# Perceiver layer on one core: causal scores in 32-row strips, the bound check at pair 13, a looped side path, and a new order of the end phase

## The chip, the cores and the metric

The kernel runs on one core of one Trainium2 chip. The metric is the device time of one execution in microseconds. The names of the engines are those of the profile: PE is TensorE with its matmuls, PEld its weight loads, DVE is VectorE, ACT is ScalarE, POOL is GpSimd and SP is SyncE, which here issues nearly all DMAs.

## The reference

Four sequences of 128 tokens with 128 channels pass through three blocks: a cross-attention to 2048 context rows per sequence, a mixed block (a gated recurrence, a causal attention, a gated feed-forward), and eight dense experts of which each token keeps two.

```python
x = x + xattn(layernorm(x), ctx)            # 16 heads of 8, 128 queries x 2048 keys, 4 sequences
h = layernorm(x)
h = h + min_gru(rmsnorm(h, w_mix))          # three 128x128 products, a scan over 128 tokens
h = h + causal_attn(rmsnorm(h, w_attn))     # 16 heads of 8, 128 x 128 scores, causal
h = h + glu_ffn(rmsnorm(h, w_ffn))          # 128 -> 512 (twice) -> 128
x = x + h
n = layernorm(x)                            # then 8 experts 128 -> 512 -> 128, all computed,
x = x + sum over the top 2 of softmax(n @ Wr) of  w_e * (relu(n @ W1[e]) @ W2[e])
```

## The kernel before

**The main loop** goes over the four sequences b, which the texts here call batches 0 to 3, and within one over 16 pairs j of score tiles. A pair is: two tiles of cross-attention scores (`scores`, line L1064, eight matmuls of 256 columns, with the keys as three 16-row terms and a row of ones in a tile `kx` of 49 rows, twice, at partitions 0 and 64), two exps of 128x1024 on ACT (L503), and the values (`values`, L1078, 16 matmuls with 9 weight columns) of the pair before. The score tiles have two PSUM buffers, so PE is at most two tiles ahead of ACT. Keys of head group g stand in `kx[:, par, g, :]`; pair 4g is the first to read group g.

**Beside the pairs** PE prepares the next batch (`ahead`, its steps placed at the pairs in `PREPARE`): two steps of queries (L1007), four of values (L999), four of keys (L992) and the sum of a score bound (L1012). DVE takes the key products out of PSUM as a high part `khi` and a low part `klo`, and when the fourth is done SP copies them in 24 DMAs, six for each group, into `kx`; the semaphores `k_rep[g]` count them.

**The check** (`shift`) comes at the head of each batch. PE and DVE load the word `fast` that DVE worked out from the bound, and branch: where no score can exceed 30 in magnitude the exps need no shift, else a side path finds the row maxima first. The profiled execution never runs the side path; its code is written out there, 64 score matmuls and 16 small ones.

**The tail** is everything after the cross-attention, in two halves: half a is batches 0 and 1, half b is batches 2 and 3. Its steps are Python generators, one for each engine. Steps of half a are placed beside the pairs of batches 2 and 3 by the lists `TAIL_PE` and `TAIL_ACT` and by the counts `SHIFT_DVE`, `SAVE_DVE`, `BESIDE_DVE` and `BESIDE_POOL`. What is left of half a, all of half b and the experts of both halves come after the loop, in the **end phase**; there the lists `PLACES_*` and `EXPERTS_*` are sort keys, by which `in_common_order` merges the streams of an engine. Every engine runs its own program in order.

**The causal attention** of a half has eight steps st, one for each sequence and group of four heads. The queries are spread into `qblk`, 16 copies of the 128-row query tile for each sequence, each masked to the 8 rows of one head by `headsel` (L314, DVE for the first sequence, POOL for the second). A step is one fp32 matmul of 128 rows by 512 columns (L1230), an exp of 128x512 (ACT L532), a causal mask on POOL (L468), and two steps later four matmuls with the values (L1241). A check of its own (`fast2`) chooses between this and a side path; half a loads the word at each step, half b once. `qblk` of half a lies in the memory of `khi`, which the key copies of batch 3 read, so DVE and POOL wait for all of `k_rep` before they write it; on DVE the wait stands ahead of `fast2`:

```python
starts = [region("khi"), region("kx", 1)]
qblk = place_half("qblk", [P, HB, H, T], starts)
...
if a == 0:
    for g in range(G):
        dve.wait_ge(k_rep[g], K_REP * B)
dve.wait_ge(bound2_sums[a], 1)
```

The expert weights `w1` are split on DVE into a high and a low part (L862, L863), in the tail of half a ahead of the first copy of its causal output; `w1` and `w2` are loaded when all scores of batch 2 are done, behind the key copies of batch 3 on SP.

## Time and profile before

| | us |
|---|---|
| three runs | 318.46, 325.09, 326.22 |
| their median | 325.09 |
| profiled execution | 316.3 |
| its span, first to last instruction | 314.6 |
| PE busy | 276.0 (88%) |
| ACT busy | 170.7 (54%) |
| DVE busy | 138.6 (44%) |
| POOL busy | 39.5 (13%) |

The span is what the trace covers; 1.7 us of the profiled time lie around it. An engine's busy time counts its instructions and not its loads of words, branches or DMA issues. "issue" in a list of waits is time in which an engine waited for nothing that the profile shows. The granted TensorE clock, as a mean over the span, is 0.945 of full speed.

### The profile page before, as it was taken

What the parts mean: (1) busy time and instruction counts of PE and PEld (TensorE: products, weight loads), DVE (VectorE), ACT (ScalarE), POOL (GpSimd) and SP (SyncE); (2) the same over time, 40 slices, a digit from 0 to 9 for tenths busy, and PEclk for the clock granted to TensorE, in tenths of its full rate; (3) what the DMA queues carried; (4) which work ended last, traced back from release to release, by engine and by line L of the source; (5) the groups of instructions that cost most, each with busy time, mean ns of one, the idle gap of its engine ahead of it and who ended that gap; (6) DMA issues with size and microseconds to landing.
All of it is one profiled execution on the core that took longest, in us unless ns stands there. A gap on an engine that the chain in (4) does not pass through costs nothing.

```text
span 314.6 us, 8452 instructions
## 1 busy us (share of the span) xinstructions
PE 276.0 (88%) x3603; PEld 205.5 (65%) x3603; DVE 138.6 (44%) x352; ACT 170.7 (54%) x242; POOL 39.5 (13%) x60
## 2 busy tenths in 40 slices
PE   7968999959999979999862499999889899989995
PEld 2646875647865758866651144777688726988994
DVE  5672437204347007375510880234477732665121
ACT  1334667973678945767771075886445243324440
POOL 3500001000000000000000773000010552000000
PEclk9975999997999969999996599999999999999999
DMA  6389891888601988101999940000000000000000
GB/s 165 51 180 163 113 244 46 102 148 121 141 2 15 129 131 119 19 3 19 128 140 123 358 179 2 2 2 2 3 2 1 0 5 2 1 2 17 2 0 17
DMA packets 5682, 22.79 MB, mean 72 GB/s; under 512 B 2355, under 2 KB 2964, under 8 KB 3540
## 3 DMA queue, kind: packets, MB, share of 16 engines
q1 hardware_dynamic: 5542, 21.96, 37.8%
q8 instruction: 34, 0.56, 0.7%
q10 hardware_dynamic: 96, 0.20, 0.3%
q14 instruction: 10, 0.08, 0.1%
HBM read 9.17 MB, written 0.26 MB: 30 GB/s over the span
## 4 chain that ended last, share of the span: by engine, by line
PE 71%; SPq 7%; DVE 6%; issue 6%; ACT 5%; DMA 3%; POOL 0%; DVEq 0%; ACTq 0%
PE ps L1078 15%; PE ps L1064 12%; PE ps L1319 9%; SPq L325 7%; PE ps L1230 6%; PE ps L992 5%; ACT probs L503 5%; PE ps L999 4%; PE ps L1007 3%; PE ps L1266 2%; PE ps L1297 2%; DMA ctxT<-in_ctx 2%; PE ps L1299 2%; PE ps L1298 2%; PE ps L1241 2%
## 5 line engine op out<-in xcount | busy, mean ns | idle before, releaser
L503 ACT ACTIVATE probs<-ps 128x1024 f32<-128x1024 f32 x128 | 123.6, 1023 | 53.2 <-PE ps L1064 52.3
L1078 PE MATMUL ps<-probs,vx 128*9 128x128 f32 x2048 | 71.6, 280 | 3.0 <-issue 2.7
L1064 PE MATMUL ps<-qx,kx 49*128 49x256 f32 x512 | 53.6, 321 | 10.7 <-issue 5.5
L1078 PEld LDWEIGHTS ps<-probs,vx 128*9 128x9 f32 x2048 | 50.5, 92 | 14.1 <-issue 4.1
L1064 PEld LDWEIGHTS ps<-qx,kx 49*128 49x128 f32 x512 | 37.4, 195 | 32.7 <-issue 17.3
L558 ACT ACTIVATE hid<-ps 128x256 f32<-128x256 f32 x64 | 22.7, 383 | 20.6 <-PE ps L1299 20.6
L1319 PE MATMUL ps<-w,hid 128*128 128x128 f32 x256 | 32.2, 276 | 1.8 <-DVE y L944 1.7
L1319 PEld LDWEIGHTS ps<-w,hid 128*128 128x128 f32 x256 | 30.2, 192 | 2.5 <-issue 2.5
L444 POOL TENSOR_TENSOR rstd<-rstd,neg_half 128x2 f32<-128x2 f32 (+1 forms) x8 | 6.2, 776 | 162.7 <-DVE rstd L789 89.9
L1297 PE MATMUL ps<-tThi,w1hi 128*128 128x256 f32 x64 | 19.7, 308 | 1.0 <-ACT hid L558 0.4
L944 DVE SCALAR_TENSOR_TENSOR y<-ps,gates,y 128x128 f32<-128x128 f32 x32 | 9.7, 345 | 22.3 <-PE ps L1319 22.3
L1230 PE MATMUL ps<-qblk_a,kT_a 128*128 128x512 f32 x16 | 10.5, 759 | 9.2 <-issue 9.2
L992 PE MATMUL ps<-ctxT,wkv 97*128 97x512 f32 x32 | 17.3, 634 | 1.4 <-DMA ctxT<-in_ctx 1.4
L1298 PE MATMUL ps<-tTlo,w1hi 128*128 128x256 f32 x64 | 18.0, 281 | 0.0
L1299 PE MATMUL ps<-tThi,w1lo 128*128 128x256 f32 x64 | 17.9, 280 | 0.0
L999 PE MATMUL ps<-wkv,ctxT 97*128 97x128 f32 x128 | 17.6, 285 | 0.0
L999 PEld LDWEIGHTS ps<-wkv,ctxT 97*128 97x128 f32 x128 | 15.3, 191 | 2.6 <-issue 2.6
L667 DVE COPY vx<-ps 128x512 f32<-128x512 f32 x12 | 8.3, 691 | 19.0 <-PE ps L999 19.0
L738 DVE COPY po_sb<-ps 128x512 f32<-128x512 f32 x4 | 2.8, 688 | 26.4 <-PE ps L1078 26.4
L532 ACT ACTIVATE e_a<-ps 128x512 f32<-128x512 f32 x8 | 4.8, 597 | 16.6 <-PE ps L1230 16.6
L660 DVE CAST khi<-ps 128x512 fp32r<-128x512 f32 x12 | 8.3, 691 | 12.3 <-PE ps L992 11.5
L1297 PEld LDWEIGHTS ps<-tThi,w1hi 128*128 128x128 f32 x64 | 12.1, 188 | 1.8 <-issue 0.9
(207 smaller groups left out, 315.5 us busy)
## 6 DMA issues: line engine op xcount, KB each, us to landing
kx<-khi SPq DMA_DIRECT2D x60, 128.0 KB, 4.7
w<-in_w SPq DMA_DIRECT2D x2, 2048.0 KB, 12.2
kx<-klo SPq DMA_DIRECT2D x30, 128.0 KB, 4.4
ctxT<-in_ctx SPq DMA_DIRECT2D x4, 768.0 KB, 7.4
wa<-in_wa SPq DMA_DIRECT2D x1, 960.0 KB, 8.0
kx<-khi SPq DMA_DIRECT2D x6, 64.0 KB, 2.5
xb<-in_x SPq DMA_DIRECT2D x1, 256.0 KB, 2.7
wout<-in_wout SPq DMA_DIRECT2D x1, 256.0 KB, 7.8
```

Of the source, the lines that this page charges most:

```text
L325: engine.dma_start(kx[HR * p + at:HR * p + at + PW, par, g, cols].bitcast(F32), (khi if part == "hi" else klo)[rows, cols].bitcast(F32)).t ...
L503: nc.scalar.activation(probs[:, m % NBUF_P, :].rearrange("p (a n) -> p a n", a=2), score_buf(m), ACT.Exp).then_inc(probs_ready, 1)
L558: nc.scalar.activation(hid[:, e % 2, c, :], bank(HID_BANKS[c], W), ACT.Relu).then_inc(hid_ready[a], 1)
L992: mm(bank(out), wkv[0:DC + 1, 0:D], ctxT[0:DC + 1, par, c * CW:(c + 1) * CW], start=True, stop=True).then_inc(k_proj, 1)
L999: last = mm(ps[:, out, bass.ts(t, P)], ctxT[0:DC + 1, par, k * P:(k + 1) * P], wkv[0:DC + 1, D:2 * D], start=True, stop=True)
L1064: last = mm(ps[:, 2 * (m % 2) + p, bass.ts(n, 2 * T)], kx[rows, par, g, k:k + P], qx[rows, b, g, :, :].rearrange("p i q -> p (i q)"), star ...
L1078: last = mm(ps[32 * i:32 * i + VW, PO + par, bass.ts(g, T)], vx[:, par, 2 * t + n, GH * g + i, :], probs[:, m % NBUF_P, bass.ts(4 * (i // ...
L1230: mm(bank(out), keys, queries, start=True, stop=True).then_inc(s2_ready[a], 1)
L1297: mm(bank(HID_BANKS[c], W), hi, tThi[:, W * a:W * a + W], start=True, stop=False)
L1298: mm(bank(HID_BANKS[c], W), hi, tTlo[:, W * a:W * a + W], start=False, stop=False)
L1299: mm(bank(HID_BANKS[c], W), lo, tThi[:, W * a:W * a + W], start=False, stop=True).then_inc(hid_out[a], 1)
L1319: last = mm(ps[:, OUT, bass.ts(b, D)], hid[:, e % 2, c, bass.ts(b, T)], w2[:, e, c, :], start=(c == 0), stop=(c == FC - 1))
```

## The change

Six edits, of which the first carries most of the others.

**Causal scores.** `qblk` holds four copies instead of 16 for each sequence: copy i keeps the rows of head i of every group (`ranksel`), and a group's matmul reads only its 32 rows of keys and queries. A step now takes two groups, with one matmul of 32 rows by 512 columns each, into two PSUM banks, so there are four steps in a half instead of eight; the exp and the mask of a step are 128x1024. DVE alone spreads the queries, in two instructions. `qblk` lies in the memory of `po_sb` and not of `khi`, and the wait for `k_rep` moves to the tile `tThi` in the end phase, which still lies there. The word `fast2` is loaded once in each half.

**Causal values** of a step follow one `yield` after the scores of the next, with stages of their own.

**The check** of batch b + 1 comes at pair 13 of batch b, the sum of its bound at pair 10 instead of 11. In batch 0 the first two score tiles are issued ahead of the check, and the exps are let go after it.

**The side path** of the check is a loop over groups and heads with eight matmuls in its body.

**The split of `w1`** is done in halves, each behind a copy of the causal output.

**The end phase**: half a's feed-forward leaves batch 3, and the lists are new.

```diff
-ST = HB * G
+ST = HB * G // 2
...
-        starts = [region("khi"), region("kx", 1)]
-        qblk = place_half("qblk", [P, HB, H, T], starts)
+        starts = [region("po_sb"), region("po_sb", 1)]
+        qblk = place_half("qblk", [P, HB, GH, T], starts)
...
-        PREPARE = (0, 1, 2, 3, 4, 5, 6, 7, 8, 9, 11)
+        PREPARE, CHECK = (0, 1, 2, 3, 4, 5, 6, 7, 8, 9, 10), 13
...
+        TAIL_PE = [NT * 2 + 2 * j for j in (1, 2, 4, 7, 8, 11, 13, 14, 15)] + [
+            NT * 3 + 2 * j for j in (1, 3, 4, 5, 6, 7, 8, 9, 11, 12, 13, 15)]
...
+        EXPERTS_B = [59.5 + 0.8 * n for n in range(4 * E)]
...
-                pool.wait_ge(qk_saved[a], 2)
-                if a == 0:
-                    for g in range(G):
-                        pool.wait_ge(k_rep[g], K_REP * B)
-                for g in range(G):
-                    causal_q_group(pool, a, 1, g).then_inc(qblk_pool[a], 1)
-                    pool.wait_ge(qblk_pool[a], g + 1)
-                yield
...
                     act.wait_ge(s2_ready[a], st + 1)
-                    nc.scalar.activation(e2[a][b][:, GH * g:GH * g + GH, :].rearrange("p i q -> p (i q)"),
-                                         bank((BY, BZ)[st % 2]), ACT.Exp).then_inc(e2_exp[a], 1)
+                    nc.scalar.activation(e2[a][b][:, 2 * GH * pair:2 * GH * pair + 2 * GH, :].rearrange("p i q -> p (i q)"),
+                                         ps[:, BY:BY + 2, :].rearrange("p n q -> p (n q)"), ACT.Exp).then_inc(e2_exp[a], 1)
...
-                if a == 0:
-                    for g in range(G):
-                        dve.wait_ge(k_rep[g], K_REP * B)
+                for b in range(HB):
+                    dve.tensor_tensor(qblk[a][:, b, :, :], qT2[a][:, bass.ts(b, T)].unsqueeze(1).broadcast_to([P, GH, T]),
+                                      ranksel[:, :].unsqueeze(2).broadcast_to([P, GH, T]),
+                                      ALU.mult).then_inc(qblk_ready[a], 1)
                 dve.wait_ge(bound2_sums[a], 1)
...
-                    link(dve.tensor_copy(w1hi[:, :, :], w1[:, :, :]))
...
+                save_attention(0)
                 if a == 0:
                     dve.wait_ge(in_w1, 16)
-                causal_shifts(range(G + 2))
-                save_attention(0)
-                causal_shifts(range(G + 2, ST))
+                    split_w1(0)
+                yield
+                causal_shifts((ST - 1,))
                 yield
                 save_attention(1)
+                if a == 0:
+                    split_w1(E // 2)
...
-            def shift(b, par):
+            def shift(b, par, issued):
...
                 with pe.If(safe >= 1):
+                    if b == 0:
+                        pe.wait_ge(scores_early, 2)
+                        pe.sem_inc(scores_ready, 2)
...
+                    with pe.Fori(0, G) as g:
+                        with pe.Fori(0, 2) as i:
+                            pe.wait_ge(q_staged, 2 * g + i + (2 * G * b + 1))
...
+                    groups = [(n, slice(GD * (2 * pair + n), GD * (2 * pair + n) + GD)) for n in range(2)]
...
+                    def causal(n, rows, start):
+                        return mm(bank(BY + n), kT2[a][rows, bass.ts(b, T)],
+                                  qblk[a][rows, b, :, :].rearrange("p i q -> p (i q)"), start=start, stop=True,
+                                  skip_group_check=True)
...
-                        mm(bank(out), keys, queries, start=True, stop=True).then_inc(s2_ready[a], 1)
+                        for n, rows in groups:
+                            last = causal(n, rows, True)
+                        last.then_inc(s2_ready[a], 1)
...
-                for st in range(ST):
+                causal_scores(0)
+                yield
+                for st in range(1, ST):
                     causal_scores(st)
-                    if st >= 2:
-                        causal_values(st - 2)
                     yield
-                for st in (ST - 2, ST - 1):
-                    causal_values(st)
+                    causal_values(st - 1)
                     yield
...
+            for m in range(2):
+                scores(0, 0, m, signal=scores_early)
+            shift(0, 0, 0)
...
-                    if j == 0 and b >= 1:
-                        shift(b, b % 2)
...
+                    if b + 1 < B and j == CHECK:
+                        shift(b + 1, 1 - b % 2, NT * b + 2 * j + 2)
```

Three places show how instructions move. The first is PE's program at the seam from batch 2 to batch 3: the check (`TENSOR_LOAD fast` and its branches), the written-out side path, then pair 0 of batch 3 with the bound of the causal check (L1190).

```order
L1019 TENSOR_LOAD fast
L1019 ISA x2
L1020 COMPARE_AND_BRANCH
L1020 UNCONDITIONAL_BRANCH
L1037 MATMUL ps<-kx,qx 128x512 x64
L1043 MATMUL ps<-ident,rowmax 1x128 x16
L1023 UNCONDITIONAL_BRANCH
L1064 MATMUL ps<-qx,kx 128x256 x8
L1078 MATMUL ps<-probs,vx 9x128 x16
L1190 MATMUL ps<-headsel,bound 1x16
```

After, the same check follows pair 13 of batch 2, and this is the end of its looped side path with what comes behind it: a transpose of half a, pair 14, and half a's query, key and value products.

```order
L1059 REGISTER_ALU
L1059 COMPARE_AND_BRANCH
L1073 MATMUL ps<-ident_r,rowmax 128x128 x16
L1050 UNCONDITIONAL_BRANCH
L1182 MATMUL ps<-ident,t_83 128x128 x2
L1097 MATMUL ps<-qx,kx 128x256 x8
L1111 MATMUL ps<-probs,vx 9x128 x16
L1217 MATMUL ps<-tT,wa 128x256
L1218 MATMUL ps<-tT,wa 128x256
L1220 MATMUL ps<-wa,tT 128x128 x2
```

So the seam itself holds no check any more, and the branch jumps over 8 and 16 matmuls where it jumped over 64 and 16.

The second is DVE's program from the causal values of half a to the split of `w1`, with the waits of each instruction; `maxsum` and `fast` are the causal check.

```order
L827 COPY v_a<-ps 128x32x8 [waits qkv_out_a]
L833 TENSOR_REDUCE maxsum_100<-ps 1x1 [waits k_rep3,k_rep2,bound2_sums_a,k_rep1,k_rep0]
L834 TENSOR_SCALAR fast_101<-maxsum_100 1x1 [waits dve_step]
L314 TENSOR_TENSOR qblk_a<-qT_a,headsel 128x512 [waits fast2_ready_a]
L314 TENSOR_TENSOR qblk_a<-qT_a,headsel 128x512 x3
L840 TENSOR_LOAD fast_101
L840 ISA x2
L738 COPY po_sb<-ps 128x512 [waits probs_used]
L862 CAST w1hi<-w_146 128x4096 [waits in_w1]
L863 TENSOR_TENSOR w1lo<-w_146,w1hi 128x4096 [waits dve_step]
```

The same stretch after:

```order
L835 COPY v_a<-ps 128x32x8 [waits qkv_out_a]
L838 TENSOR_TENSOR qblk_a<-qT_a,ranksel 128x512 x2
L842 TENSOR_REDUCE maxsum_103<-ps 1x1 [waits bound2_sums_a]
L843 TENSOR_SCALAR fast_104<-maxsum_103 1x1 [waits dve_step]
L847 TENSOR_LOAD fast_104 [waits fast2_ready_a]
L847 ISA x2
L746 COPY po_sb<-ps 128x512 [waits probs_used]
```

The wait for the key copies is gone from it, the queries are spread ahead of the check, and the split of `w1` has moved behind the first copy of the causal output.

The third is PE's program at the start of the end phase: half b's transposes, output product and first norm among half a's last steps, then the first expert (L1297).

```order
L1129 MATMUL ps<-ident,po_sb 128x128 x8
L1147 MATMUL ps<-ident,t 128x128 x2
L1135 MATMUL ps<-ident,oN_b 128x128 x2
L1140 MATMUL ps<-wx,oT_b 128x128 x2
L1284 MATMUL ps<-wr,tT 128x8 x2
L1297 MATMUL ps<-tThi,w1hi 128x256
L1298 MATMUL ps<-tTlo,w1hi 128x256
L1299 MATMUL ps<-tThi,w1lo 128x256
```

After, the four steps of half a's feed-forward (L1317) come first, each with a step of half b behind it, and this follows them:

```order
L1317 MATMUL ps<-tT,wa 128x256 x2
L1324 MATMUL ps<-wout,hT_a 128x128 x8
L1182 MATMUL ps<-ident,t_83 128x128 x2
L1201 MATMUL ps<-tT,wa 128x256
L1202 MATMUL ps<-tT,wa 128x256
L1203 MATMUL ps<-tT,wa 128x256
```

Half a's last norm, its router product and only then the first expert stand behind these: the feed-forward of half a and the recurrence of half b now precede the experts.

## Rows read from the trace of the kernel before

**Rows 1.** Busy time by stretch: start:end, length, then busy us (instructions) of PE, PEld, DVE, ACT, POOL, granted clock, DMA share, GB/s.

```profile
162.10:225.70 63.60, 51.05 (x802) 33.16 (x802) 23.98 (x44) 37.32 (x45) 16.39 (x14) 0.89 0.33 89
225.70:230.50 4.80, 3.00 (x20) 2.32 (x21) 3.03 (x10) 0.37 (x1) 0.00 (x0) 1.00 0.00 0
230.50:284.10 53.60, 50.21 (x380) 40.07 (x380) 31.80 (x107) 20.18 (x51) 13.14 (x16) 1.00 0.01 2
284.10:314.60 30.50, 26.33 (x224) 25.81 (x224) 7.79 (x35) 11.29 (x33) 0.00 (x0) 0.99 0.03 9
```

**Rows 2.** PE's waits, longest first: us in total, times, longest.

```profile
PE ps L1230 <- issue: 9.9, 6, 8.0
PE ps L1064 <- issue: 5.5, 3, 2.5
```

**Rows 3.** Timeline around the causal attention of half a: start, length, instruction, [idle before].

```profile
174.35 0.16 DVE L833 TENSOR_REDUCE maxsum<-ps 1x1 f32<-1x16 f32 x1 [12.16 <-DMA kx<-khi]
...
174.72 5.47 DVE L314 TENSOR_TENSOR qblk_a<-qT_a,headsel 128x512 f32<-128x512 f32 x4
177.04 3.78 PE L1230 MATMUL ps<-qblk_a,kT_a 128*128 128x512 f32 x4 [7.96 <-issue]
...
180.89 2.29 DVE L862 CAST w1hi<-w 128x4096 fp32r<-128x4096 f32 x1
...
183.22 4.73 DVE L863 TENSOR_TENSOR w1lo<-w,w1hi 128x4096 fp32r<-128x4096 f32 x1
```

**Rows 4.** Timeline of PE at the seams into batches 1, 2 and 3.

```profile
67.23 0.74 PE L1064 MATMUL ps<-qx,kx 49*128 49x256 f32 x8 [1.12 <-ACT probs L503]
...
71.39 0.87 PE L1078 MATMUL ps<-probs,vx 128*9 128x128 f32 x10 [2.66 <-issue]
...
72.19 2.08 PE L1007 MATMUL ps<-tT,wqb 128*128 128x128 f32 x8
...
76.21 1.16 PE L1007 MATMUL ps<-tT,wqb 128*128 128x128 f32 x8
...
112.88 1.22 PE L1064 MATMUL ps<-qx,kx 49*128 49x256 f32 x8 [1.58 <-issue]
...
162.10 0.74 PE L1064 MATMUL ps<-qx,kx 49*128 49x256 f32 x8 [1.51 <-ACT probs L503]
...
166.76 0.50 PE L1064 MATMUL ps<-qx,kx 49*128 49x256 f32 x4 [2.47 <-issue]
...
167.19 1.89 PE L1078 MATMUL ps<-probs,vx 128*9 128x128 f32 x32
```

**Rows 5.** The chain that ended last, pieces of it: start, length, what.

```profile
80.12 0.67 PE ps L1064 x8
80.78 0.99 PE ps L1078 x32
...
187.34 0.32 issue
187.66 1.13 PE ps L1230 x2
188.78 0.34 PE ps L1241 x8
...
211.46 1.92 PE ps L1266 x8
...
218.63 1.09 PE ps L1273 x8
```

**Rows 6.** Timeline: start of batch 0, the bound of batch 2, half a's split tokens.

```profile
24.64 1.22 PE L1064 MATMUL ps<-qx,kx 49*128 49x256 f32 x8 [1.41 <-issue]
25.53 1.94 ACT L503 ACTIVATE probs<-ps 128x1024 f32<-128x1024 f32 x2 [6.18 <-PE ps L1064]
...
101.49 0.22 DVE L676 SCALAR_TENSOR_TENSOR bound<-kabs,vec,qabs 128x1 f32<-128x1 f32 x1
...
228.96 0.43 DVE L906 TENSOR_TENSOR tTlo<-tT,tThi 128x256 fp32r<-128x256 f32 x1
```

More of the change, by code:

```diff
@@ L904, in tail @@
                 dve.wait_ge(normed_saved[a], 4)
+                if a == 0:
+                    for g in range(G):
+                        dve.wait_ge(k_rep[g], K_REP * B)
                 link(dve.tensor_copy(tThi[:, mine], tT[:, mine]))
@@ L1209, in causal_scores @@
                     with pe.If(safe2[0] < 1):
-                        mm(masks, ident_bf[:, :], mask_bf[:, :].unsqueeze(1).broadcast_to([P, GH, T]), start=True,
-                           stop=False, skip_group_check=True)
-                        for i in range(GH):
-                            last = mm(ps[:, out, bass.ts(i, T)], qblk[a][:, b, GH * g + i, :], kT2[a][:, bass.ts(b, T)],
-                                      start=False, stop=True, skip_group_check=True)
+                        for n, rows in groups:
+                            mm(masks(n), ident_bf[:, :], mask_bf[:, :].unsqueeze(1).broadcast_to([P, GH, T]), start=True,
+                               stop=False, skip_group_check=True)
+                            for i in range(GH):
+                                last = mm(ps[:, BY + n, bass.ts(i, T)], qblk[a][rows, b, i, :], kT2[a][rows, bass.ts(b, T)],
+                                          start=False, stop=True, skip_group_check=True)
@@ L1216, in causal_scores @@
                         last.then_inc(max2_scores[a], 1)
                         pe.wait_ge(rowmax2_ready[a], st + 1)
-                        for i in range(GH):
-                            last = mm(ps[0:1, out, bass.ts(i, T)], rmax2[:, st % 2, i:i + 1], ident[:, :], start=True,
-                                      stop=True, skip_group_check=True)
+                        for h in range(2 * GH):
+                            last = mm(ps[:, BY + h // GH, bass.ts(h % GH, T)], rmax2[:, h:h + 1].broadcast_to([P, P]),
+                                      ident_r[:, :],
+                                      start=True, stop=True, skip_group_check=True)
@@ L1228, in causal_scores @@
-                        mm(bank(out), keys, queries, start=False, stop=True, skip_group_check=True).then_inc(s2_ready[a], 1)
+                        for n, rows in groups:
+                            h = 2 * GH * pair + GH * n
+                            row = slice(rows.start, rows.start + 1)
+                            mm(bank(BY + n), ones2[row, :], e2[a][b][row, h:h + GH, :].rearrange("p i q -> p (i q)"),
+                               start=True, stop=False, skip_group_check=True)
+                            mm(masks(n), ident_bf[:, :], maskT_bf[:, :].unsqueeze(1).broadcast_to([P, GH, T]), start=False,
+                               stop=False, skip_group_check=True)
+                            last = causal(n, rows, False)
@@ L1229, in causal_scores @@
+                        last.then_inc(s2_ready[a], 1)
                     with pe.Else():
-                        mm(bank(out), keys, queries, start=True, stop=True).then_inc(s2_ready[a], 1)
+                        for n, rows in groups:
+                            last = causal(n, rows, True)
+                        last.then_inc(s2_ready[a], 1)
                 def causal_values(st):
-                    b, g = st // G, st % G
+                    b, pair = st // 2, st % 2
                     pe.wait_ge(e2_ready[a], st + 1)
@@ L1236, in causal_values @@
                         pe.wait_ge(po_saved, (HB + 1, B)[a] + 2)
[L1237 removed]
+                    if st == 2:
                         pe.wait_ge(po2_saved[a], 1)
[L1239 to L1243 removed]
+                    for g in (2 * pair, 2 * pair + 1):
+                        for i in range(GH):
+                            h = GH * g + i
+                            last = mm(ps[32 * i:32 * i + VW, BX, bass.ts(g, T)], v2[a][:, b, h, :], e2[a][b][:, h, :],
+                                      start=True, stop=True, skip_group_check=True)
+                    if pair == 1:
                         last.then_inc(po2_out[a], 1)
```

188 lines of the change are left out of this document (103 added, 85 removed).

## The prediction

> **What bounds the kernel now.** I cut the span at the seams first [rows 1]. The end phase, from 225.7 to 314.6, holds 79.5 us of PE work (3.0 + 50.2 + 26.3) in 88.9 us: PE is the bound there. Batch 3, from 162.1 to 225.7, holds 51.1 us in 63.6, at a granted clock of 0.89 as a mean; here PE waits. The list of PE's waits [rows 2] says for what: 9.9 us ahead of the causal scores, 8.0 of them at once, and 5.5 us in three waits ahead of cross-attention scores. The timeline names the first [rows 3]: DVE sits idle for 12.16 us until the last key copy lands at 174.35, only then works out the causal check and `qblk`, and PE, with the check behind it, starts at 177.04 after 7.96 us. At the seams between batches the timeline shows five stops [rows 4]: 1.12, 1.58 and 1.51 us at the check itself (two of them put down to an exp), and 2.66 and 2.47 us a little behind it, in the middle of a group of matmuls. After the longer ones work runs at half rate: eight query matmuls take 2.08 us at 72.19 and 1.16 at 76.21, a pair's values 1.89 at 167.19. Elsewhere a pair with nothing beside it costs PE 0.67 + 0.99 = 1.66 us [rows 5], and its two exps 1.94 [rows 6]; with a tail step beside it PE is the longer of the two.
>
> **The change part by part.** All terms are against the profiled execution, 316.3 us with a span of 314.6.
>
> *Start.* The first two tiles' scores (1.22 us at half rate) now stand ahead of the check and the 1.41 us that it costs there, so the first exp at 25.53 [rows 6] comes about that much earlier: **-1.0**, bounds -1.4 and 0, the latter if the check ends no sooner than now.
>
> *The check at pair 13, its path as a loop.* At the seams into batches 1 and 2 go: 1.12 + 2.66 us of waiting, with 0.6 on the ten values at 71.39 and 0.9 on the queries at 72.19; then 1.58, with 0.5 on the scores at 112.88 and as much on values and queries as the third seam's 0.9 and the first's 0.9 [rows 4, 5]. That is 9.2 us, and the third check's 1.5. Back come three checks at pair 13, where PE stands still for as long; behind it are queued the next scores, and ACT has two exps, 1.94 us, to live on while PE does 0.99 of values and the check, so most of each 1.3 us counts: +3.9. The bound's sum at pair 10 waits for DVE, whose bound of batch 2 ended at 101.71 [rows 6], about a microsecond after PE would get there; behind that wait stand the next scores: 0.6 of it three times, +1.8. Net 9.2 + 1.5 - 3.9 - 1.8 = 5.0: **-5**. The 2.66 and 2.47 are the part I cannot see moved: they follow a jump over 80 matmuls while the key copies fill the DMA engines, and pair 13 of batches 1 and 2 lies in the same copies. If they and the half rate come again at pair 13, the term is +2; if even the checks hide, -9. I take a value in the middle, nearer to the gain, as the jump is now over 24.
>
> The Trainium skill, "Runtime: NRT & Kernel Launch", section "Instruction fetch mechanics", says that code streams in sequentially in 16 KiB blocks and that a taken branch whose target is not in the current two of them has to wait for a DMA. By that rule the short jump would find its target and the term would be -9; the rows show only that two of the four checks are followed by such a stop.
>
> *Batch 3.* The wait goes, since `qblk` no longer lies under the copies: -8.0. What is late next is pair 4's group of keys and so on to pair 12, which comes some 25 us behind pair 0 at 162.1, while the last copy lands at 174.3 [rows 3]: nothing. Causal scores at half rate go, 3.78 for two steps against 2 x 1.13: -1.5 [rows 3, 5]. The 2.47 with the 0.9 of slow values go as at the other seams: -3.3. Eight causal steps of 1.13 + 0.34 + 0.32 (scores, values, the gap at the branch) become four of 1.13 + 2 x 0.34 + 0.32, if the two 32-row matmuls run beside each other: 14.3 - 8.5, **-5.8**; if one after the other, 4 x 1.13 less of it, -1.3. No row has a 32-row matmul; the nearest is the cross-attention's eight of 256 columns on two 64-row strips, 0.67 us where 8 x 256 columns at 2.4 GHz make 0.85, and the values' four column strips do better: 32 records of 128 columns, 4096 in all, take 0.99 us [rows 5], where one after the other would take 1.7. I take the overlap. The feed-forward leaves: 2 x 1.92 + 2 x 1.09, -6.0. Together -24.6. Against it, four pairs now carry nothing, and there the exps' 1.94 rules and not 1.66: +1.1. Batch 3 becomes 63.6 - 23.5 = 40.1 us, over ACT's own sum of 16 x 1.94 and four exps at 1.0: **-23.5**, bounds -25 and -15 (no overlap, and the stops of the seam return).
>
> On DVE the split of `w1` now stands behind the first causal output and ahead of the second. It waits for the load that let it start at 180.89, and a half costs (2.29 + 4.73) / 2 = 3.5 us [rows 3]. Pair 6 comes at about 177, so DVE may stand from there to 184; queued behind it is the copy of the second output, which PE gives out only at pair 9, then the second half and the normalisation, which PE wants at pair 12. I cost it at nothing; without that cover it is up to 3.5. The two spreads of `qblk`, the wider exp and mask and POOL's lost work lie beside PE work.
>
> The skill speaks against the strips in one place: "TensorEngine Tiling (Array Packing)", "Key Properties", says that a change of the tiling mode drains the engine. The chain shows no time between scores in two row strips and values in four column strips [rows 5]: 80.12 + 0.67 is 80.79, and the values start at 80.78. If instead all that the eight scores take beyond half of 0.85 were drains, 0.24 each, two switches in each of eight steps would make 3.8 us, and the sum -21.
>
> *End phase.* The feed-forward comes in: +6.0. Half b's causal steps save (1.13 + 0.34) x 8 - (1.13 + 0.68) x 4 = 4.5: -4.5. The start grows longer: from the first feed-forward matmul at 211.46 to the split tokens at 229.4 half a needed 18 us [rows 5, 6], with three whole pairs, 5 us, between them; without these some 13 to 16 us, against 4.8 before the first expert now [rows 1]. PE work in there is 6.0 + 3.0 and the recurrence's few matmuls, some 11 us, so PE idles 3 to 5 us instead of 1.8: +3. Sum **+4.5**, bounds +1 (the later idles shrink as the causal chain has more expert work between its steps) and +9 (idles of this length brought half rate at the seams).
>
> Sum: -1 - 5 - 23.5 + 4.5 = **-25 us**: a profiled time near 291.3.
>
> **The rivals.** (1) *The strips do not overlap*: +4.5 in batch 3 and as much in the end phase, -16, 300. Against it stand the two rows of strips above. (2) *The stops move with the check*: +7, -18, 298. For it: the copies are under way at pair 13 too; against it: the shorter jump. (3) *A new wait in batch 3* in place of the copies, on DVE's split or on the spread: what is saved of the 8.0 and of the rate after it is lost again, -12 to -15, 303. Against it: DVE has 24 us of work in 63.6 [rows 1]. (4) *Slower*: the new start of the end phase idles, PE drops to 1.2 GHz and stays there. Its 79.5 + 1.5 us of work would cost as much again; the gain is gone once 25 us of work run at half rate. At 31 us that is 2% slower, 323. For it: each stop of 2.47 or more was followed by half rate [rows 4]; against it: at the first seam it was over within 5 us.
> (5) *The change does less than it says*: should PE still come to the causal scores only after the copies, the sum keeps the feed-forward's move and the causal steps: about -12, 304.
>
> **How the numbers follow.** Forecast 0.63, rival (1) 0.11, (2) 0.13, (3) 0.05, (4) 0.03, (5) 0.05. The median of before, 325.09, lies 8.8 us over the profiled execution and the fastest run, 318.46, 2.2 over it. Less 25 they give 300, 291 and 293; I say 295. The range reaches from the best ends of the terms that I hold possible together (-1.4 - 9 - 24 + 2.5, so 284, and 282 for a little more) to rivals (1) to (3) on the median's level, 309. Within 2%, 6.5 us, is about what a measurement cannot tell from no change. Faster by more than that: forecast, (1), (2) and most of (3) and (5), with 0.02 off for what I have not seen: 0.91; slower: 0.03; the rest 0.06.
>
> **What would show it.** After: causal scores of half a start at pair 1 with no wait of over 2 us; two L1244 groups of a step together take near 1.1 us, not 2.2; batch 3 lasts 38 to 43 us; query matmuls at the heads of batches 1 and 2 take 1.1 and not 2.1; the first expert comes 13 to 17 us after the last values, and from there to the end some 78 us. The forecast is wrong if stops of 2.5 us stand at pair 13, if batch 3 is over 48 us, or if the end phase is over 98.

## The result, and the profile after

The changed kernel takes 299.86 us, median of four runs (296.87 to 303.81), where 295 was predicted with a range of 282 to 309. Its ratio to the kernel before on the same chip is 0.937 [0.923, 0.951]; a second measurement, on another occasion, gave 0.950 [0.944, 0.956]. Both ratios take the faster executions of each kernel alone, since some of either run a few per cent longer at a lower granted clock. The profiled execution took 300.58 us with a span of 298.5, so 16.1 us of span went where the terms made 25.

Stages are cut where they were cut before. In the rows by stretch (columns as in [rows 1]) batch 3 comes first, then the end phase in three pieces:

```profile
158.21:202.19 43.98, 38.76 (x769) 27.10 (x769) 13.48 (x25) 35.10 (x38) 5.27 (x5) 1.00 0.49 131
202.19:212.70 10.51, 8.57 (x49) 6.57 (x48) 8.16 (x28) 1.91 (x5) 1.01 (x1) 1.00 0.01 2
212.70:226.40 13.70, 9.96 (x38) 8.85 (x39) 9.02 (x44) 4.00 (x11) 1.39 (x2) 0.50 0.00 1
226.40:298.50 72.10, 66.81 (x572) 60.56 (x571) 26.97 (x96) 27.31 (x70) 5.76 (x6) 1.00 0.02 5
```

Batch 3 went from 63.60 us [rows 1] to 43.98. TensorE (PE) is busy for 38.8 of them, 12.3 less than before, and idle for 5.2 in place of 12.5. The end phase went from 88.90 us (4.80 + 53.60 + 30.50 in [rows 1]) to 96.31, and one piece of it, 13.7 us long, ran at a granted clock of 0.50, which is 1.2 GHz. Up to the head of batch 3 the gain is 162.10 - 158.21 = 3.9 us. So: -3.9, -19.6, +7.4.

The timeline of PE has these rows at its stops and behind them, up to the end of batch 3 (start, length, instruction, idle before it):

```profile
57.04 0.20 PE L1036 MATMUL ps<-headsel,bound 128*1 128x16 f32 x2 [0.98 <-DVE bound L672]
...
64.72 0.73 PE L1097 MATMUL ps<-qx,kx 49*128 49x256 f32 x8 [1.30 <-ACT probs L495]
...
70.58 1.16 PE L1031 MATMUL ps<-tT,wqb 128*128 128x128 f32 x8
...
106.63 1.02 PE L1097 MATMUL ps<-qx,kx 49*128 49x256 f32 x8 [1.60 <-ACT probs L495]
107.59 1.90 PE L1111 MATMUL ps<-probs,vx 128*9 128x128 f32 x32
...
152.93 0.41 PE L1182 MATMUL ps<-ident,t 128*128 128x128 f32 x2 [1.43 <-issue]
...
163.44 1.13 PE L1244 MATMUL ps<-qblk_a,kT_a 32*128 32x512 f32 x4 [1.08 <-issue]
...
178.88 0.62 PE L1291 MATMUL ps<-e_a,v_a 128*9 128x128 f32 x14 [1.44 <-issue]
```

The bound's sum (L1036) waits for VectorE (DVE) by 0.98 us, and does so in each of batches 0 to 2. Each check at pair 13 costs 1.30 to 1.60 us; the two put down to an exp are the same stop, since the exp had nothing to work on. The second stops of 2.66 and 2.47 us [rows 4] are gone, and the first queries of batch 1 take 1.16 us where they took 2.08. But behind the check of batch 1 the clock fell: a pair's values take 1.90 us in place of 0.99 [rows 5]. The causal scores begin at pair 1 with no wait for copies, behind 1.08 us at the load of the word that tells which path to take; and in the middle of causal values PE stops for 1.44 us.

In the end phase, two rows of the same timeline bound the half rate:

```profile
214.68 1.22 PE L1201 MATMUL ps<-tT,wa 128*128 128x256 f32 x2 [2.04 <-DVE tT L592]
...
220.82 0.55 PE L1348 MATMUL ps<-tThi,w1hi 128*128 128x256 f32 x1 [1.24 <-DVE gates L934]
```

The first two gate matmuls of half b take 1.22 us for the 0.70 that the same two take at full rate (at 215.33 in the kernel with nine fillers below), and the first expert comes 220.82 - 202.19 = 18.6 us after the last values, in place of 4.8 before.

### The profile page after: what moved, and what is told of

Same layout as the page of the kernel before. It is cut to its first block, busy times and chain, and to the rows that moved or that the text cites. A ratio compares the mean times of both kernels' runs of the same rounds, so it can differ in the third digit from the quotient of the medians.

```text
span 298.5 us, 8401 instructions
## 1 busy us (share of the span) xinstructions
PE 265.1 (89%) x3603; PEld 204.9 (69%) x3603; DVE 130.5 (44%) x352; ACT 169.1 (57%) x234; POOL 23.4 (8%) x44
## 3 DMA queue, kind: packets, MB, share of 16 engines
q1 hardware_dynamic: 5542, 21.96, 39.1%
## 4 chain that ended last, share of the span: by engine, by line
PE 70%; issue 10%; DVE 10%; ACT 6%; DMA 2%; SPq 1%; POOLq 0%; POOL 0%; DVEq 0%; ACTq 0%
PE ps L1111 17%; PE ps L1097 13%; PE ps L1370 8%; ACT probs L495 6%; PE ps L1016 5%; PE ps L1023 4%; PE ps L1031 3%; PE ps L1244 3%; PE ps L1348 3%; PE ps L1349 2%; PE ps L1350 2%; DMA ctxT<-in_ctx 2%; PE ps L1291 1%; DVE kabs L629 1%; DVE y L968 1%
## 5 line engine op out<-in xcount | busy, mean ns | idle before, releaser
L1111 PE MATMUL ps<-probs,vx 128*9 128x128 f32 x2048 | 69.6, 278 | 0.0
L1097 PE MATMUL ps<-qx,kx 49*128 49x256 f32 x512 | 52.8, 318 | 7.3 <-ACT probs L495 7.2
L1097 PEld LDWEIGHTS ps<-qx,kx 49*128 49x128 f32 x512 | 36.7, 192 | 30.3 <-ACT probs L495 17.9
L1348 PE MATMUL ps<-tThi,w1hi 128*128 128x256 f32 x64 | 20.9, 326 | 1.5 <-DVE gates L934 1.2
L1349 PE MATMUL ps<-tTlo,w1hi 128*128 128x256 f32 x64 | 19.1, 298 | 0.0
L1350 PE MATMUL ps<-tThi,w1lo 128*128 128x256 f32 x64 | 19.0, 296 | 0.0
L1348 PEld LDWEIGHTS ps<-tThi,w1hi 128*128 128x128 f32 x64 | 13.2, 207 | 2.8 <-issue 2.0
L656 DVE CAST khi<-ps 128x512 fp32r<-128x512 f32 x12 | 8.3, 692 | 12.3 <-PE ps L1016 11.5
L1349 PEld LDWEIGHTS ps<-tTlo,w1hi 128*128 128x128 f32 x64 | 13.3, 208 | 0.0
L1350 PEld LDWEIGHTS ps<-tThi,w1lo 128*128 128x128 f32 x64 | 13.2, 206 | 0.0
## 6 DMA issues: line engine op xcount, KB each, us to landing
w<-in_w SPq DMA_DIRECT2D x2, 2048.0 KB, 12.5
```

Of the source, the lines that this page charges most:

```text
L1097: last = mm(ps[:, 2 * (m % 2) + p, bass.ts(n, 2 * T)], kx[rows, par, g, k:k + P], qx[rows, b, g, :, :].rearrange("p i q -> p (i q)"), star ...
L1111: last = mm(ps[32 * i:32 * i + VW, PO + par, bass.ts(g, T)], vx[:, par, 2 * t + n, GH * g + i, :], probs[:, m % NBUF_P, bass.ts(4 * (i // ...
L1348: mm(bank(HID_BANKS[c], W), hi, tThi[:, W * a:W * a + W], start=True, stop=False)
L1349: mm(bank(HID_BANKS[c], W), hi, tTlo[:, W * a:W * a + W], start=False, stop=False)
L1350: mm(bank(HID_BANKS[c], W), lo, tThi[:, W * a:W * a + W], start=False, stop=True).then_inc(hid_out[a], 1)
```

## The experiments

Ten kernels built on the changed one, and that one again. Stretches are compared inside profiled executions, since times of one kernel spread by some 2 % (296.87 to 303.81 us above).

**The check and the bound.** Three kernels take the seams apart: the bound back at pair 11; the check back too; the check where the change put it, but with its path written out.

```diff
-PREPARE, CHECK = (0, 1, 2, 3, 4, 5, 6, 7, 8, 9, 10), 13
+PREPARE, CHECK = (0, 1, 2, 3, 4, 5, 6, 7, 8, 9, 11), 13
```

> The changed kernel with one number back: the step that sums the score bound at pair 11 of a batch, as in the kernel before, with the check left at pair 13. Theory (the bound asked for at pair 10 is early by one pair, because VectorE's chain behind the last key projection takes longer than a pair, and TensorE waits 0.98 us for it three times): at pair 11 the wait is gone, the pairs from 11 to 13 come 0.9 to 1.2 us earlier in each of batches 0 to 2, batch 3 begins about 3 us earlier, and the span is 295 to 296. Rival (the wait only moves on to the check, which reads the bound's word two pairs later): the check's stop grows by as much, batch 3 begins where it did, span 298 to 299.

Second, besides that line:

```diff
+                    if b >= 1 and j == 0:
+                        shift(b, b % 2, NT * b)
...
-                    if b + 1 < B and j == CHECK:
-                        shift(b + 1, 1 - b % 2, NT * b + 2 * j + 2)
```

> The changed kernel with the check back at the head of the next batch, ahead of its first scores, and the sum of the bound back at pair 11; the unbounded-score path stays a loop. Theory (the place of the check was worth something by itself): by the pair-by-pair times of the two traces the seams gained 10.5 us, the checks at pair 13 gave 3.8 back and the bound at pair 10 gave 3.5 back, so undoing all three costs 3 us: span 301 to 302, with ScalarE idle over 2 us at each seam. Rival (the loop alone did it: the written-out path made the stops at the seams, and a short check costs 1.2 us wherever it stands): the seams stay short, the bound's 3 us come back, span 295 to 296.

Third:

```diff
-                    with pe.Fori(0, G) as g:
-                        with pe.Fori(0, 2) as i:
+                    for g in range(G):
+                        for i in range(2):
```

> The changed kernel with the unbounded-score path written out again on TensorE (32 score tiles of it one after the other) in place of the two loops around four of them, the check still at pair 13; the path isn't taken with these data. Theory (what is jumped over sets the stops behind a check: in the kernel before there was a second stop of 2.5 to 2.7 us some 3 us behind it, in the changed kernel there is none): second stops of over 2 us come back behind two or three of the checks, batch 3 begins 4 to 7 us later, span 302 to 306. Rival (the stops went because the check moved): first stops of 1.3 to 1.6 us as before and no second ones, batch 3 begins within 1.5 us of where it did, span 297 to 300.

From the starts of the score matmuls: us from pair 10 to pair 13, added over batches 0 to 2, and from pair 13 over the seam (to pair 2 of the next batch, at the third seam to pair 1).

| kernel | pairs 10 to 13 | over the seam | together |
|---|---|---|---|
| before | 18.1 | 45.9 | 64.0 |
| changed | 20.9 | 39.3 | 60.2 |
| bound at 11 | 20.5 | 39.7 | 60.2 |
| bound at 11, check at the head | 21.2 | 38.3 | 59.5 |
| path written out, check at 13 | 20.9 | 42.2 | 63.1 |

Figures over the seam that differ by less than some 4 us are not told apart by one profile each: in five other kernels whose code is the changed one's up to the head of batch 3 (one strip, the late load, 22 fillers, nine fillers, and the first of the two that combine edits, all below) they are 38.0 to 41.7. With the loop, the move of the check to pair 13 shows no gain: with the check at the head the seams cost 38.3 us, 1.0 less than at pair 13. That kernel's stops at the seams, from its timeline of PE, are the plain ones, with full rate right behind them:

```profile
67.53 0.74 PE L1097 MATMUL ps<-qx,kx 49*128 49x256 f32 x8 [1.54 <-issue]
...
108.60 0.74 PE L1097 MATMUL ps<-qx,kx 49*128 49x256 f32 x8 [1.57 <-issue]
...
157.54 0.74 PE L1097 MATMUL ps<-qx,kx 49*128 49x256 f32 x8 [1.11 <-ACT probs L495]
```

Its span is 298.1 and its ratio 0.948 [0.927, 0.969], as the changed kernel's; the theory's 301 to 302 fell. Of the rival, the seams came true and the bound's 3 us didn't: they came in batches 0 and 1 and were lost in batch 2. The kernel with the bound at 11 and the check at 13 shows why, and shows that its own theory fell too (span 301.6, ratio 0.968 [0.947, 0.989]). In its timeline:

```profile
105.31 0.74 PE L1097 MATMUL ps<-qx,kx 49*128 49x256 f32 x8 [2.25 <-issue]
...
146.31 0.65 PE L1207 MATMUL ps<-ident,hs_a 128*128 128x128 f32 x2 [1.49 <-DVE hs_a L816]
...
175.19 0.60 PE L1291 MATMUL ps<-e_a,v_a 128*9 128x128 f32 x5 [3.30 <-issue]
```

In batch 2 DVE has the scan of half a's recurrence queued behind the bound, so a bound that PE sums a pair later makes the scan late by 1.49 us; the check of batch 1 takes 0.65 us longer, with half rate behind it; and a stop inside the causal values of batch 3 happens to be 3.30 us.

With the path written out, in its one execution, batch 3 begins at 165.52, 7.3 us later than in the changed kernel's profile, 0.95 of it from a later start; span 306.8. That is about the theory's size, but not its mechanism. One second stop came, behind the first check of all, and it isn't over 2 us; behind the others there was none. The rest is rate. Its timeline of PE and two stretches by their start and end:

```profile
32.57 1.24 PE L1111 MATMUL ps<-probs,vx 128*9 128x128 f32 x17 [1.42 <-issue]
```

```profile
24.88:38.74 13.86, 11.58 (x113) 8.95 (x112) 3.86 (x6) 5.82 (x6) 0.00 (x0) 0.59 0.99 148
167.77:183.21 15.44, 14.30 (x188) 8.42 (x184) 0.69 (x1) 9.94 (x11) 2.19 (x2) 0.67 0.94 261
```

In the changed kernel the same stretches take 11.29 us at 0.65 and 12.31 at 1.00. So with either edit alone, the loop or the move, the seams into batches 1 to 3 show no second stop of 2.5 us in the profiles taken; the written-out path's 42.2 us in the table are hardly outside the 38.0 to 41.7 of the looped one, and what it costs beyond a stop of 1.42 and one of 0.55 is half rate, which also varies from execution to execution. How much of it is the path's doing, one profile can't say.

**The strips.**

```diff
-groups = [(n, slice(GD * (2 * pair + n), GD * (2 * pair + n) + GD)) for n in range(2)]
+groups = [(n, slice(GD * 2 * pair, GD * 2 * pair + GD)) for n in range(2)]
```

> The changed kernel with both groups of each causal score step reading the same 32 rows, those of the step's first group: the same 16 matmuls of the same size, but the second head group's scores are computed from the first one's rows, so that part of the output is not the reference's. Theory (two 32-row matmuls on different rows run side by side, which halves a step): a step's pair of matmuls takes 2.1 to 2.2 us in place of 1.13; 8 steps, about 1 us each on a TensorE that is the bound in batch 3 and nearly so in the end phase: batch 3 takes 48 in place of 44 us, span 305 to 307. Rival (a 32-row matmul is short by itself, and the rows don't matter): the pair stays at 1.1 us, span 298 to 299.

A causal step in the timeline of the changed kernel is in the rows above (163.44, 1.13 us); here it is:

```profile
163.50 1.98 PE L1244 MATMUL ps<-qblk_a,kT_a 32*128 32x512 f32 x4 [0.82 <-issue]
```

and the group of batch 3's causal scores took (line, shapes, count, busy us, mean ns), first in the changed kernel, then with one strip:

```profile
L1244 PE MATMUL ps<-qblk_a,kT_a 32*128 32x512 f32 x16 | 4.5, 640 | 1.1 <-issue 1.1
```

```profile
L1244 PE MATMUL ps<-qblk_a,kT_a 32*128 32x512 f32 x16 | 7.9, 613 | 0.8 <-issue 0.8
```

The theory holds: on different rows the two run side by side, and that is worth 0.85 us a step, 3.4 us in batch 3 and 3.4 in the end phase. Batch 3 took 46.4 us and the end phase 98.6, against 44.0 and 96.3; the span rose by 5.0, less than 6.8, as the stop of 1.44 inside the causal values didn't happen here and the end phase ran less of its time at half rate (a mean of 0.97 against 0.93). Ratio 0.963 [0.928, 0.998].

**The wait.**

```diff
+                if a == 0:
+                    for g in range(G):
+                        dve.wait_ge(k_rep[g], K_REP * B)
                 for b in range(HB):
                     dve.tensor_tensor(qblk[a][:, b, :, :], ...
```

> The changed kernel with VectorE's wait for the last batch's key copies put back ahead of the two instructions that spread the causal queries of half a (in the changed kernel they no longer need it). Theory (the removed wait was worth the 8 us that the forecast gave it): the last copy is issued at 166.9 us and lands some 4.6 us later, so the spread begins at about 172 in place of 157.8, takes 2.6 us, and the first causal scores come at about 175 in place of 163.4; TensorE is the bound of batch 3, so 9 to 12 us come on top: batch 3 takes 53 to 56 us in place of 44, span 307 to 310. Rival (TensorE makes most of it up, since ScalarE has the two next score tiles meanwhile and the causal work has slack behind): at most 4 us, span below 303.

One profiled execution, span 317.7, 3.1 us over that of the kernel before. Its timeline, DVE first, then PE, and two stretches:

```profile
179.79 1.29 DVE L841 TENSOR_TENSOR qblk_a<-qT_a,ranksel 128x512 f32<-128x512 f32 x2 [13.95 <-DMA kx<-khi]
```

```profile
182.36 2.08 PE L1247 MATMUL ps<-qblk_a,kT_a 32*128 32x512 f32 x4 [12.05 <-issue]
```

```profile
63.78:80.96 17.18, 16.23 (x221) 11.64 (x217) 2.62 (x4) 9.69 (x10) 0.00 (x0) 0.60 0.93 139
166.16:222.42 56.26, 41.77 (x769) 28.57 (x769) 13.89 (x25) 35.00 (x38) 5.06 (x5) 0.85 0.39 102
```

DVE waits 13.95 us for the copies, PE 12.05, half rate follows, and batch 3 takes 56.3 us in place of 44.0: 12.3 more, just past the theory's upper end, and the largest single cause found. Most of the other 7 us of the 19 isn't the edit's: 0.9 come from a later start, and the stretch from 63.78 to 80.96, behind the first check at pair 13 and ahead of anything that was edited, took 17.2 us at a clock of 0.60, where it took 12.9 at 1.00 in the changed kernel's profile.

**The load and the stop.** In the changed kernel's trace the two microseconds from 176 hold, by DMA queue (packets, MB, share of 16 engines):

```profile
q1 hardware_dynamic: 54, 0.80, 95.7%
q8 instruction: 1, 0.02, 2.7%
```

One packet of code among 54 of data, just ahead of the matmuls at 178.88 that the stop holds up.

```diff
+            sp.wait_ge(scores_ready, NT * 3 + 16)
             sp.dma_start(w2[:, :, :, :], w2_d)
```

> The changed kernel with the load of the second expert weight (2 MB) held back until 16 of batch 3's 32 score tiles are done; it is needed only behind the loop. In the changed kernel all DMA engines are 96 to 103 % busy from 158 to 180 us, and TensorE stops for 1.44 us at 178.9, in the middle of the causal values, for nothing that the profile shows as a wait, just behind a transfer of the instruction queue. Theory (the stop is TensorE waiting for its own instructions, whose transfer stands behind the weights'): with the DMA engines free from about 174 the stop goes, batch 3 gets 1 to 1.7 us shorter, span 296.5 to 297.5. Rival (the stop has nothing to do with the load): it stays, span 298 to 299, or it comes back later in the batch, when the held load runs.

The stop went (the causal values at 176.61 follow without one), and batch 3 took 43.43 us, part of it at half rate; span 296.2, ratio 0.946 [0.916, 0.976]. Less of a gain than the stop was long. Nor does the run show that the load made the stop: with the load in its old place the stop is 0.43 us in the kernel with nine fillers, and none over 0.2 us stands there with one strip or in the unedited kernel's second profile. In the combined kernel below, which holds the load back too, a stop stood again, earlier, while the first weight was still coming in. Its timeline of PE:

```profile
174.04 0.40 PE L1298 MATMUL ps<-e_a,v_a 128*9 128x128 f32 x5 [1.66 <-issue]
```

What PE waits for in such stops can be read from the packets of that instruction queue, 16 KB each, in the traces. These are stops without a releaser that stand in the middle of main-loop matmuls or causal values, away from the load of a word; the last column is the time from the end of the last code packet to the end of the stop.

| kernel | stop, us | its end | code packet's end | between |
|---|---|---|---|---|
| before | 2.66 | 71.39 | 69.79 | 1.60 |
| before | 2.47 | 166.76 | 165.33 | 1.43 |
| changed | 0.28 | 172.44 | 171.03 | 1.41 |
| changed | 1.44 | 178.88 | 177.46 | 1.42 |
| bound at 11 | 3.30 | 175.19 | 173.89 | 1.30 |
| bound at 11, check at the head | 0.80 | 178.65 | 177.18 | 1.47 |
| path written out | 1.42 | 32.57 | 31.07 | 1.50 |
| path written out | 0.55 | 49.26 | 47.78 | 1.48 |
| combined, load late | 1.66 | 174.04 | 172.66 | 1.38 |

However long the stop, it ends 1.3 to 1.6 us behind a code packet, where such packets end 4 to 12 us apart; the four others over 0.2 us, in the kernels with fillers and with the bound at 11, do too. At the loads of the causal word that time is anything from 0.0 to 7.5 us. By this timing these stops, the second stops of the kernel before among them, are PE waiting for its code. That the code came late because of the data is not shown: most of these stops fall where the DMA engines are full, but during those of 0.80 and 0.55 us they were busy for 0.05 and 0.09. A run with the first weight out of the way as well was not made, since DVE needs that weight there.

**The clock in the end phase.**

```diff
+            def keep_busy(n):
+                for _ in range(n):
+                    mm(bank(2, W), wa[:, 0:P], wa[:, 0:W], start=True, stop=True)
...
+                if a == 1:
+                    keep_busy(8)
                 pe.wait_ge(normed_saved[a], 1)
```

and in the same way 5 and 1 between half a's down-projections, 1 ahead of half b's first normalised tokens, 2 ahead of the logits, 5 ahead of the first expert.

> The changed kernel, with 22 matmuls of 128x256 more in the end phase (the weight tile against itself, into a PSUM bank that is free there, never read), put where TensorE waits between 210 and 221 us. In the changed kernel's trace the granted clock is 0.50 from about 213 to 226 us, behind stretches in which TensorE stood idle. Theory (the half rate costs time in the end phase): with TensorE kept busy the clock stays at 1.0, the hidden layers of the first experts go back from 0.41 to 0.28 us a matmul, and from the last values to the end it takes 92 to 93 us in place of 96.3; span about 295. Rival (the chain over VectorE, ScalarE and GpSimd sets the end there, and TensorE's rate doesn't count): 95.5 to 97.5 us for that stretch, span 298 to 300, with the clock up.

The second has 4 in the place of 8, and 2, 0, 0, 1 and 2 at the others.

> As the first run with filler matmuls, but with 9 of them in place of 22, each group shorter than the wait that it fills (there the clock stayed at 1.0, but the groups were longer than the waits, and the gates of half b's recurrence came 14.3 us after the last values in place of 12.5). Theory (the half rate costs 3 us or more once the fillers delay nothing): clock 1.0 from the last values on, the first expert's matmul 18 us behind the last values or less, 93 to 94 us to the end in place of 96.3, span 295 to 296. Rival (the chain through the other engines takes up what the clock gives): 95.5 to 96.5 us, as with 22 fillers (95.6).

By stretch, from the last values to the end, first with 22, then with 9:

```profile
202.47:298.10 95.63, 89.28 (x701) 80.14 (x700) 44.15 (x165) 33.02 (x85) 8.16 (x9) 1.00 0.01 4
```

```profile
202.84:295.90 93.06, 85.27 (x675) 75.03 (x674) 44.14 (x165) 32.99 (x85) 8.16 (x9) 1.00 0.01 4
```

Both hold the clock at 1.00. With 22 the fillers delayed what they stood ahead of by nearly as much as the clock gave (the first expert comes 19.4 us after the last values); with 9 the end phase is 3.3 us shorter than the changed kernel's 96.31, though PE has 4 us of useless work, and the first expert comes 17.0 us after the last values. So the half rate cost some 3.3 us in that profile. Ratios 0.948 [0.927, 0.970] and 0.932 [0.917, 0.947].

**A version that beats both.** The unedited kernel ran again beside two that combine the edits.

> The changed kernel once more, unedited, for the two below to be set beside on the same chip: ratio 0.93 to 0.945, and in its profile the half clock behind the last values again, with some 96 us from there to the end.

The ratio is 0.950, just over what was expected. The profiled execution took 307.05 us (span 304.9). Batch 3 and end phase, by stretch:

```profile
164.16:209.35 45.19, 41.39 (x769) 28.40 (x769) 13.47 (x25) 35.05 (x38) 5.08 (x5) 0.92 0.47 128
209.35:304.90 95.55, 84.58 (x657) 74.97 (x656) 44.14 (x165) 33.13 (x85) 8.17 (x9) 0.95 0.01 4
```

The half clock behind the last values is there again, for less of the phase, and 95.55 us to the end is within 0.8 of the first profile. The longer time lies ahead of it: from pair 1 to the head of batch 3 it takes 135.3 us in place of 130.2.

```diff
+                        if (a, e, c) == (0, 0, 2):
+                            pe.wait_ge(logits_saved[0], 1)
...
-                pe.wait_ge(logits_saved[0], 1)
```

> The changed kernel with what helped in the runs so far: the second expert weight loaded in the middle of batch 3 and seven small filler matmuls in the end phase; besides, the first two hidden tiles of the first expert no longer wait for VectorE to have read half a's logits, since their PSUM banks are others (the two fillers that stood there go). Theory (the three add up): batch 3 in 43.0 to 43.5 us, 91 to 92.5 us from the last values to the end, span 292 to 294, ratio 0.915 to 0.925. Rival (the first experts start earlier but then wait for half b's chain, so the third edit gives nothing): 93 us to the end, span 294 to 296, ratio 0.925 to 0.93.

```diff
+PREPARE = [(0, 1, 2, 3, 4, 5, 6, 7, 8, 9, n) for n in (11, 11, 10)]
+                    if b >= 1 and j == 0:
+                        shift(b, b % 2, NT * b)
```

> The kernel above with the check back at the head of the next batch and the sum of the bound at pair 11 in batches 0 and 1, at pair 10 in batch 2 (where, at pair 11, it made the scan of half a's recurrence late by 1.5 us). Theory (with the loop the place of the check is worth nothing, the bound one pair later gives about 1 us in each of two batches): batch 3 begins 2 to 3.5 us earlier than in the kernel above, span 289 to 292. Rival (the check at the head lets ScalarE run dry, as the stops of 1.5 us there show, and takes back what the bound gives): batch 3 begins within 1 us of where it does above.

| kernel | median us | ratio to before |
|---|---|---|
| changed | 301.78 | 0.950 [0.944, 0.956] |
| load late, fillers, earlier expert | 297.09 | 0.936 [0.931, 0.941] |
| the same, check at the head, bound at 11, 11, 10 | 295.41 | 0.926 [0.919, 0.933] |

Batch 3 and end phase of the second, then of the third, by stretch:

```profile
158.57:202.65 44.08, 38.62 (x769) 27.06 (x769) 13.48 (x25) 35.03 (x38) 5.07 (x5) 1.00 0.49 128
202.65:295.40 92.75, 84.69 (x671) 74.42 (x670) 44.05 (x165) 32.74 (x85) 8.17 (x9) 1.00 0.01 4
```

```profile
156.40:201.16 44.76, 41.12 (x769) 28.31 (x769) 12.38 (x21) 34.23 (x37) 5.06 (x5) 0.92 0.47 127
201.16:294.00 92.84, 84.73 (x671) 74.47 (x670) 44.07 (x165) 32.71 (x85) 8.16 (x9) 1.00 0.01 4
```

The earlier expert gave next to nothing (92.75 against 93.06 without it), as its rival said; the late load gave nothing that shows (44.08). What the second kernel has over the changed one is the clock. In the third the stretches of the table above add to 18.7 + 37.6 = 56.4 us, 3.9 less than in the changed kernel; from the first scores to the head of batch 3 it needs 130.4 us (25.98 to 156.40), the second kernel 136.6 (21.96 to 158.57). Not all of that is the edit's: from pair 1 to the head of batch 3 the mean clock was 0.99 in the third and 0.95 in the second. Its theory holds there (batch 3 begins 2.2 us earlier), though 44.76 us in batch 3, part of it at half rate, kept the span at 294.0. The two intervals lie clear of the unedited kernel's, run on the same chip; between the two they still overlap.

## Why the prediction came out as it did

**Start, -1.0.** The first scores stand at 23.93 in place of 24.64 [rows 6], but pair 1 comes at 28.03 where it came at 27.79, so +0.2. The first key projection began 0.8 us later, behind its input (9.16 against 8.39 us in the two timelines); without that, some -0.5 of the term is left.

**The check, -5.** From pair 1 to the head of batch 3 it takes 130.2 us in place of 134.3: -4.1. The seams less the checks gave 6.5 where the working had 9.2 + 1.5 - 3.9 = 6.8. The bound at pair 10 cost 2.8 where it had 1.8, since each wait is 0.98 and not 0.6. So both sums were near, the first partly by luck, as 38.0 to 41.7 us at the seams of the same code would make it 4.2 to 7.9. The reason held in part. The shorter jump, for which the working leant to the gain, fits what was seen: with the path as a loop no second stop came at either place. The move, whose saved checks it credits as well, gave nothing besides, since with the loop the check is as cheap at the head. Nor did rival (2) come: no stop over 1.6 us stands at pair 13, though half rate does, behind the check of batch 1 here. The cited page of the Trainium skill on instruction fetch, "Runtime: NRT & Kernel Launch", section "Instruction fetch mechanics", has a taken branch wait for a DMA where its target is not in the blocks at hand. No run here shows that by itself: the second stops went with the short jump, but with the long one at pair 13 too, and stops of the same timing stand far from any check (0.55 us at 49.26 with the path written out). The -9 that the prediction drew from it took the checks as hidden besides, and they still stop PE for 1.3 to 1.6 us.

**Batch 3, -23.5.** It was -19.6. Four of its steps held: the wait of 8.0 is gone, the strips overlap (a step at 1.13, so rival (1) is out), the feed-forward's 6 us left, and DVE's split hid; the last two are read from the rows, as neither was undone alone. "Key Properties" in the Trainium skill's "TensorEngine Tiling (Array Packing)" has a change of tiling mode drain the engine; with the next scores at 164.50 behind the step at 163.44 the trace shows no gap there, though it only models the ends of matmuls. Two steps failed. "The 2.47 with the 0.9 of slow values go": they went, but stops of 0.28 and 1.44 inside the causal values came in their place, 1.7 us together. The working looked for such stops at the seams only, and so took them for a thing of the check; they are waits for PE's code and come at other places too, in some executions and not in others. And "the gap at the branch": the sum lets eight gaps of 0.32 become four and saves 1.3, but [rows 2] leave only 1.9 us for five gaps, of which 1.3 lie in batch 3, and one of 1.08 at the word's load came in their place, 1.1 less saved. The rest of the 3.9 is 0.5 us more of waiting for exps than the 1.1 of the working, and 0.6 of PE's own work. The wait put back cost more, 12.3, than the 8.0 of the forecast, half rate included: PE stood still from about 4 us into the batch, where it stood still from about 7 in the kernel before. Batch 3's 44.0 us lie just outside the 38 to 43 named.

**End phase, +4.5.** It was +7.4, and 226.40 to 298.50 at full rate shows nothing strange: with the clock held, it is 93.06 - 88.90 = +4.2. So the sum of feed-forward, causal steps and idle start came near as a whole, and what it left out was the rate: from 209 to 213 us PE was busy for 2.0 of 4, from 212.7 on the clock was 0.50, with two more idles of 2.04 and 1.24 us in it, and it came back only at 226.4, when PE had worked without a break since 220.8. That was rival (4)'s mechanism, given 0.03 as a way to a slower kernel; as a part of the likeliest case it cost 3.3 us and belonged into the sum and not only into its bound of +9. The first expert came after 18.6 us, outside the 13 to 17 named, and after 17.0 with the clock held.

The range held the time. Of the 8.9 us of span by which the sum was too good, 3.9 fell in batch 3 (1.7 by the stops for code, 1.1 by the gap at the branch), 2.9 in the end phase (the clock's 3.3), 0.9 at the check and its bound, and 1.2 at the start, 0.8 of it the late input.

## What to carry to other kernels

Where idles move into a phase that TensorE bounds, look at the granted clock there and count the work behind them at half rate in the sum itself; fillers shorter than the waits gave it back here, and longer ones gave back 0.7 us of 3.3. A stop with no releaser that stands near a branch need not be the branch's: see when the last packet of the instruction queue ended ahead of it, since a wait for code can come back at any other place. Look at a second execution before crediting an edit with the end of such a stop. When a change makes a piece of code both shorter and stand elsewhere, try the two apart before crediting the one that was meant.

## What was not expected

Twenty-two matmuls of filler cost 2.6 us more than nine (95.63 against 93.06), at the same clock. And with the check at pair 13 the clock fell more often than with the check at the head. In nine of ten profiled executions with the check at pair 13 (the changed kernel twice and eight variants) work right behind the check of batch 0 or of batch 1 ran at half rate; in the two with the loop and the check at the head none did. The bound's wait of 0.98 us at pair 10 does not decide it, since the kernel with the bound at 11 is among the nine: its first scores behind the stop of 2.25 us took 0.74 us, and the next took twice that.

```profile
107.19 1.51 PE L1097 MATMUL ps<-qx,kx 49*128 49x256 f32 x8
```

Two executions are too few to call it shown.
